# Four-bit feed-forward inputs of all eight batches built in the preceding stage, and the stages unrolled

### What is the reference?

```python
def fp4_quant_dequant(x):                       # blocks of 16 along the last dim
    scale = jnp.maximum(jnp.max(jnp.abs(xb), axis=-1, keepdims=True) / 6.0, 1e-12)
    idx = jnp.searchsorted(_MID, jnp.abs(xb / scale))
    q = _GRID[idx] * jnp.sign(xn) * scale       # grid 0, .5, 1, 1.5, 2, 3, 4, 6
def fp4_linear(x, w): return fp4_quant_dequant(x) @ fp4_quant_dequant(w).T
def _L1_ffn_ref(x, w_gate, w_up, w_down):       # w_gate, w_up: 352 x 128; w_down: 128 x 352
    h = silu(fp4_linear(x, w_gate)) * fp4_linear(x, w_up)
    return fp4_linear(h, w_down)
def _L1_attn_ref(x, Wq, Wk, Wv):                # one head of 128, causal over all 512 rows
    return softmax(mask(x @ Wq @ (x @ Wk).T / sqrt(128))) @ (x @ Wv)

x = x + 0.5 * _L0_ffn_ref(_layernorm(x), ...)   # moe0
x = x + _L0_attn_ref(_layernorm(x), ...)        # attn0
x = x + 0.5 * _L0_ffn_ref(_layernorm(x), ...)   # moe1
x = x + 0.5 * _L1_ffn_ref(_layernorm(x), ...)   # ffn0
x = x + _L1_attn_ref(_layernorm(x), ...)        # attn1
x = x + 0.5 * _L1_ffn_ref(_layernorm(x), ...)   # ffn1
```

### What does the change do?

The input of a feed-forward stage is made, batch by batch, in the stage ahead of it (moe1 for ffn0, attn1 for ffn1), with tiles of its own, and the transposed input of all eight batches is kept on chip. What follows too late for the stage ahead (batch 7 and the last copy of batch 6 in ffn0; batches 6 and 7 and the last copy of batch 5 in ffn1) is placed among the first units of the feed-forward stage. moe1, both feed-forward stages and attn1 are written out instead of looped. In attn1 the norm moves from VectorE to GpSimd and one step earlier, the statistics one step earlier, and the copy of K from VectorE to ScalarE. The next stage's statistics are taken later in a feed-forward stage, and its norm is on GpSimd. ffn0's first TensorE work waits for single semaphores of moe1, not for all of it.

```diff
--- before.py
+++ after.py
...
+        f_xT = [carve(S) for _ in range(NB)]
...
-        f_xT = [carve(S), sb("f_xT1", [P, S])[:, :]]
...
-        yn_pair = [yn, sb("yn1", [P, TPB, D])]
+        f_yn = sb("f_yn", [P, TPB, D])
+        f_mv = sb("f_mv", [P, TPB, 2])
+        f_st6 = sb("f_st6", [P, TPB, 6])
+        f_pow = sb("f_pow", [P, TPB])
+        f_rstd = sb("f_rstd", [P, TPB])
+        f_shift = sb("f_shift", [P, TPB])
...
+        def ln_norm_pool(pool, s, T, n):
+            pool.wait_ge(s["rstd"], T.of(1, n + 1))
+            pool.wait_ge(s["yT"], T.of(1, n))
+            wide = [P, TPB, D]
+            xs = x[:, T.tile(n):T.tile(n) + TPB, :]
+            nc.gpsimd.tensor_tensor(yn[:, :, :], xs, mv[:, :, 0:1].broadcast_to(wide), ALU.subtract).then_inc(s["nch"], 1)
+            pool.wait_ge(s["nch"], T.of(1, n + 1))
+            by = rstd[:, :].rearrange("p (t a) -> p t a", a=1).broadcast_to(wide)
...
+        def a_bn(dve, q, b, updated, count):
+            s, B = q[0], q[1] + b
+            dve.wait_ge(updated, count)
+            for t in range(TPB):
+                nc.vector.bn_stats(f_st6[:, t, :], x[:, b * TPB + t, :]).then_inc(s["dch"], 1)
...
+        def a_aggr(dve, q, b):
+            s, B = q[0], q[1] + b
+            for t in range(TPB):
+                dve.wait_ge(s["dch"], TPB * B + t + 1)
+                if t == 0:
+                    dve.wait_ge(s["rstd"], B)
+                nc.vector.bn_aggr(f_mv[:, t, :], f_st6[:, t, :]).then_inc(s["stat"], 1)
...
+        def a_rstd(pool, q, b):
+            s, B = q[0], q[1] + b
+            pool.wait_ge(s["stat"], TPB * (B + 1))
+            pool.wait_ge(s["yn"], TPB * B)
+            nc.gpsimd.tensor_scalar(f_pow[:, :], f_mv[:, :, 1], LN_EPS, None, ALU.add).then_inc(s["pch"], 1)
+            pool.wait_ge(s["pch"], XLINKS * B + 1)
+            nc.gpsimd.tensor_tensor(f_rstd[:, :], f_pow[:, :], minus_half[:, :], ALU.pow).then_inc(s["pch"], 1)
+            pool.wait_ge(s["pch"], XLINKS * B + 2)
+            nc.gpsimd.tensor_tensor(f_shift[:, :], f_mv[:, :, 0], f_rstd[:, :], ALU.mult).then_inc(s["pch"], 1)
+            pool.wait_ge(s["pch"], XLINKS * B + 3)
+            nc.gpsimd.tensor_tensor(f_shift[:, :], f_shift[:, :], minus_one[:, :], ALU.mult).then_inc(s["rstd"], 1)
...
+        def a_norm(act, q, b, tiles):
+            s, B = q[0], q[1] + b
+            if tiles[0] == 0:
+                act.wait_ge(s["rstd"], B + 1)
+                act.wait_ge(s["xq"], before((XSTEPS - 1) * (B - 1) + X_ACT, True))
+            for t in tiles:
+                nc.scalar.activation(f_yn[:, t, :], x[:, b * TPB + t, :], ACT.Identity, scale=f_rstd[:, t:t + 1],
+                                     bias=f_shift[:, t:t + 1]).then_inc(s["yn"], 1)
...
+        def a_step(eng, q, b, *ks):
+            s, B = q[0], q[1] + b
+            for k in ks:
+                if k:
+                    eng.wait_ge(s["xq"], (XSTEPS - 1) * B + k)
+                else:
+                    eng.wait_ge(s["yn"], TPB * (B + 1))
+                    eng.wait_ge(s["xf"], B)
+                if k == XSTEPS - 1:
+                    eng.wait_ge(s["yT"], B)
+                x_steps()[k]().then_inc(s["xf" if k == XSTEPS - 1 else "xq"], 1)
+
...
+        def a_transpose(pe, q, b, o):
+            s, B = q[0], q[1] + b
+            pe.wait_ge(s["xf"], B + 1)
+            pe.wait_ge(s["xT"], B)
+            for t in range(TPB):
+                last = nc.tensor.transpose(o[:, t * P:(t + 1) * P], f_x[:, t * P:(t + 1) * P], ident[:, :])
+            last.then_inc(s["yT"], 1)
+
+        def a_copy(act, q, b, o):
+            s, B = q[0], q[1] + b
+            act.wait_ge(s["yT"], B + 1)
+            nc.scalar.activation(f_xT[b], o[:, :], ACT.Copy).then_inc(s["xT"], 1)
...
-        def steps(eng, batches, body, base=0):
+        def steps(eng, batches, body, base=0, unroll=False):
 
             n = NB // batches
+            if unroll:
+                for i in range(n):
...
+        def moe_prepared(name, T, g):
+
+            if not ahead(name):
+                return []
+            at = [(2 * T.i + n, g - o) for n, o in ((-2, -CH), (-1, 0), (0, CH))]
+            return [(b, k) for b, k in at if b >= 0 and 0 <= k < 2 * CH]
...
+                    for b, k in prepared(T, g):
+                        if k == 5:
+                            a_bn(dve, fed(name), b, s["acc"], Turn(0, 2, base).of(1, b + 1))
+                        if k == 6:
+                            a_aggr(dve, fed(name), b)
+                        if k == 11:
+                            a_step(dve, fed(name), b, 0)
+                        if k == 12:
+                            a_step(dve, fed(name), b, 1, 2, 3)
+                        if k == 14:
+                            a_step(dve, fed(name), b, 6)
+                        if k == 15:
+                            a_step(dve, fed(name), b, 7)
...
+        def ffn_late(name):
+
+
+            tail = {0: ("bn",), 1: ("norm",), 3: ("steps",), 4: ("v", "mag"), 5: ("t",), 6: ("q",), 7: ("T",)}
+            plan = [(u, k, NB - 1) for u, ks in tail.items() for k in ks]
+            if feeder(name).startswith("moe"):
+                return plan + [(2, "T", NB - 2)]
+            mid = {0: ("steps",), 1: ("v", "mag"), 2: ("t",), 3: ("q",), 5: ("T",)}
+            shifted = {u + (2 if u else 0): ks for u, ks in tail.items()}
+            plan = [(u, k, NB - 1) for u, ks in shifted.items() for k in ks]
+            return [(2, "T", NB - 3)] + [(u, k, NB - 2) for u, ks in mid.items() for k in ks] + plan
 
         def ffn_vector(dve, name):
             s, base = M[name]
...
-                    if follows and t == 0:
-                        x_step(T, n, 0)
-                        x_step(T, n, 1)
-                        x_step(T, n, 2)
-                        x_step(T, n, 3)
...
+            for u in range(NU + 3):
+                late(u)
+                if u < NU:
+                    product(T, u)
+                    h_step(T, u, 1)
+                if 0 <= u - 1 < NU:
+                    h_step(T, u - 1, 7)
+                if u < NU:
+                    h_step(T, u, 2)
+                    h_step(T, u, 3)
+                    h_step(T, u, 4)
+                if 0 <= u - 1 < NU:
+                    h_step(T, u - 1, 8)
+                if 0 <= u - 3 < NU:
+                    add_out(T, u - 3)
+                if u == NU - 5 and following(name):
+                    dve.wait_ge(s["acc"], T.at(JF, UPB))
+                    ln_stats(dve, *following(name)[0:2], 0, TPB)
+            dve.wait_ge(s["acc"], T.at(JF, NU))
             nc.vector.engine_nop().then_inc(done[name], 1)
...
+                host, host_base = M[feeder(name)]
+                pe.wait_ge(host["t"], Turn(NPAIR, 2, host_base).at(G, 0))
+                pe.wait_ge(host["oT"], Turn(NPAIR, 2, host_base).at(2, 0))
+                pe.wait_ge(host["wT"], Turn(NPAIR, 2, host_base).at(2, 0))
+                moved = min(b for _, k, b in ffn_late(name) if k == "T")
+                pe.wait_ge(s["xT"], q[1] + moved)
+            else:
+                pe.wait_ge(after(name), 1)
+            for u in range(NU + 3):
+                if u < NU:
+                    gate_up(T, u)
+                if 0 <= u - 2 < NU:
+                    transpose_h(T, u - 2)
+                if u == 3 and feeder(name).startswith("moe"):
+                    pe.wait_ge(host["acc"], Turn(NPAIR, 2, host_base).of(1, 0))
+                if 0 <= u - 3 < NU:
+                    down(T, u - 3)
+                for at, k, b in ffn_late(name):
+                    if at == u and k == "T":
+                        a_transpose(pe, q, b, bank[7])
 
 
 
         J1 = 2 * TPB
...
+        def attn1_prepared(T, j):
+
+            if not ahead("attn1"):
+                return []
+            at = [(c, J1 * T.i + j - 7 - TPB * c) for c in range(NB)]
+            return [(c, k) for c, k in at if 0 <= k < 12]
...
+                    for b, k in attn1_prepared(T, j):
+                        if k == 1:
+                            a_bn(dve, fed("attn1"), b, s["acc"], TPB * (b + 1))
+                            a_aggr(dve, fed("attn1"), b)
+                        if k == 6:
+                            a_step(dve, fed("attn1"), b, 0, 1, 2, 3)
+                        if k == 8:
...
-                            if qt == 0:
-                                ln_norm(dve, s, T, n)
-                            if qt == 2:
-                                copy_k(T, n)
-                            if qt == 3:
-                                copy_v(T, n)
...
+            def copy_k(T, n):
+                act.wait_ge(s["pk"], T.of(1, n + 1))
+                nc.scalar.activation(a_k[n % 2], bank[6][:, :], ACT.Copy).then_inc(s["kc"], 1)
...
+                    if qt == 2 and J1 * T.i + j < (NB - 2) * TPB:
+                        ln_rstd(pool, s, T, n + 1)
+                    if j < J1 and qt == 3 and J1 * T.i + j < (NB - 2) * TPB:
```

(196 more changed lines are left out.)

166 lines of the change are left out of this document (47 added, 119 removed), and 2 rows, old and new, of the table kinds.

### Where does the old version spend its time?

How to read it: one execution, slowest core, us unless ns; L and a number is a source line. 1 busy time by engine, 2 the same in 40 slices (tenths; PEclk the granted TensorE clock), 3 DMA queues, 4 the chain that set the end, 5 groups by cost and what they waited for, 6 DMA issues and landing times. The chain is left out here.

```text
span 1445.0 us, 21862 instructions
## 1 busy us (share of the span) xinstructions
PE 1263.8 (87%) x5882; PEld 791.8 (55%) x5882; DVE 967.2 (67%) x2784; ACT 709.1 (49%) x1817; POOL 296.8 (21%) x343
## 2 busy tenths in 40 slices
PE   4999999799999999999999599999966668876665
PEld 3666665455555555555555366666545555654554
DVE  5566675567676767777776456666577865668884
ACT  3444444366666666666666244444444423444442
POOL 1000001112121212112111000000156541126663
PEclk8999999899999999999999899999968889997877
DMA  8222221000000000000000022222100000000002
GB/s 226 80 72 86 78 81 44 1 1 1 1 1 2 1 2 1 0 0 1 1 1 1 28 79 71 88 80 76 50 1 0 0 0 1 1 1 1 0 1 58
DMA packets 32403, 44.08 MB, mean 31 GB/s; under 512 B 3944, under 2 KB 14384, under 8 KB 32304
## 3 DMA queue, kind: packets, MB, share of 16 engines
q1 hardware_dynamic: 32304, 42.97, 9.8%
HBM read 40.60 MB, written 2.36 MB: 30 GB/s over the span
## 5 line engine op out<-in xcount | busy, mean ns | idle before, releaser
L1142 ACT ACTIVATE arena<-bank,nmax 128x512 f32<-128x512 f32 (+3 forms) x512 | 264.5, 530 | 195.0 <-DVE nmax L1038 195.0
L1038 DVE CUSTOM_DVE_ANT_0 bank<-bank,mask_kq 128x512 f32<-128x512 f32 (+3 forms) x512 | 238.7, 518 | 145.6 <-PE bank L918 145.3
L686 ACT ACTIVATE hbuf<-tbuf 128x512 f32<-128x512 f32 x256 | 161.2, 632 | 249.8 <-DVE tbuf L584 246.9
L584 DVE SCALAR_TENSOR_TENSOR tbuf<-bank,wb 128x512 f32<-128x512 f32 x256 | 175.2, 690 | 158.4 <-PE bank L790 142.6
L797 PE MATMUL bank<-hbuf,downT 128*128 128x512 f32 x512 | 262.6, 596 | 10.7 <-ACT hbuf L686 10.7
L788 PE MATMUL bank<-yT_hi,upT_hi 128*128 128x512 f32 x256 | 184.2, 720 | 1.7 <-DVE woT_lo L358 1.7
L918 PE MATMUL bank<-q,k 64*128 64x512 f32 (+3 forms) x1024 | 174.6, 459 | 11.2 <-DVE k L1030 7.1
L1201 POOL TENSOR_TENSOR vscaled<-arena,rinv 128x512 f32<-128x512 f32 x64 | 66.9, 1045 | 435.2 <-DVE rinv L1049 435.2
L927 PE MATMUL bank<-arena,vscaled 128*64 128x512 f32 (+3 forms) x1024 | 152.0, 439 | 0.3 <-issue 0.3
L918 PEld LDWEIGHTS bank<-q,k 64*128 64x128 f32 x1024 | 91.1, 187 | 95.4 <-ACT arena L1142 47.0
L427 POOL TENSOR_SCALAR rstd_pow<-mv 128x4 f32<-128x4 f32 x48 | 16.2, 338 | 547.5 <-DVE mv L394 545.6
(11 more groups left out here) (180 smaller groups left out, 2183.2 us busy)
## 6 DMA issues: line engine op xcount, KB each, us to landing
wb<-w_scratch SPq DMA_DIRECT2D x128, 256.0 KB, 3.1
out_dram<-x_res SPq DMA_DIRECT2D x1, 2048.0 KB, 8.7
arena<-in_L_attn_W_qkv_dram SPq DMA_DIRECT2D x3, 512.0 KB, 8.9
arena<-in_L_ffn_w_down_dram SPq DMA_DIRECT2D x1, 1024.0 KB, 7.5
arena<-in_L_attn_W_o_dram SPq DMA_DIRECT2D x1, 512.0 KB, 7.0
x_res<-in_L_attn_x_dram SPq DMA_DIRECT2D x1, 256.0 KB, 2.9
w_scratch<-wT SPq DMA_DIRECT2D x16, 16.0 KB, 1.4
arena<-in_L_ffn_w_down_dram SPq DMA_DIRECT2D x1, 176.0 KB, 3.3
```

Of the source, the lines that this page charges most:

```text
L584: nc.vector.scalar_tensor_tensor(tbuf[g % 3][:, :], bank[g % 3][:, :], 0.0, wb[g // CPE % WBR][:, :], ALU.max, ALU.mult).then_inc(s["t"], 1)
L686: nc.scalar.activation(hbuf[g % 3][:, :], tbuf[g % 3][:, :], ACT.Square).then_inc(s["h"], 1)
L1038: nc.vector.tensor_tensor_reduce(bank[c % 4][:, 0:w], bank[c % 4][:, 0:w], mask_kq[:, 0:w], -1.0, FAR, ALU.add, ALU.min, nmax[g % 2][:, m: ...
L1142: nc.scalar.activation(prob[g % 2][:, h, ROWS[kt]:ROWS[kt + 1]], bank[c % 4][:, 0:S - kt * P], ACT.Exp, scale=-1.0, bias=nmax[g % 2][:, m: ...
```

### How fast was the old version?

| | |
|---|---|
| median of 3 runs | 1450.83 us |
| the profiled execution | 1447.57 us, its span 1445.0 us |
| TensorE busy | 1263.8 us (87%) |
| VectorE busy | 967.2 us (67%) |
| ScalarE busy | 709.1 us (49%) |
| GpSimd busy | 296.8 us (21%) |

### What was expected?

The prediction took a GpSimd chain to bound the feed-forward period, with TensorE as second bound. From 1450.8 us it took 88 off the feed-forward stages and added 12 in moe1 and attn1: 1375 us, between 1350 and 1406.

### Did it help?

Run time went down by 4.7%.

The changed kernel takes 1381.5 us (median of 4 runs, 1377.9 to 1386.3) against 1450.4 us before it on the same chip; the ratio is 0.9527, with a 95% interval of 0.9490 to 0.9564. Its profiled execution, the longest of the four, took 1386.3 us with a span of 1384.3 us.

A forecast was written before the change was run, and what follows sets the result against it.

The forecast's parts named there:

- feed-forward term: Both feed-forward stages: 94 us less from shorter units, about 4 and 8 back, some 3 per stage saved; about 88 less.
- feeders' term: moe1 and attn1, which take in the moved input work: together 12 us more, 8 of it at full cost in moe1.
- a chain through GpSimd: Feed-forward stages: next batch's root, norm and rounding queue on GpSimd with the current two units, setting the 17.1 us period.
- 5.4 us per unit: Feed-forward stages after the change: TensorE's bound at clock 0.79, so 10.8 us per batch instead of 17.1.
- The late inputs: Batches prepared inside the feed-forward stages, one in the first and two in the second: give back about 4 and 8 us.
- The starts: Start of each feed-forward stage, without the wait for its first input: saves some 3 us per stage.
- the earlier norm: In attn1: together with the missing loop it gives something back; no size stated.
- The way to the other side: attn1: inserted steps hold up the softmax chain, 10 us more per batch; about 1455 us; chance of slower 0.03.

### Why was the prediction right in its direction and near in its sum, and which terms were wrong?

The forecast was 1375 us: 88 us less in the two feed-forward stages, 12 us more in the two stages that feed them. The measured time was 1381.5 us. In the profiled execution, of 1386.3 us, the feed-forward stages gave 62 us and the feeders cost 3.4; in another profile of the same kernel, of 1372.9 us, they gave 76 and cost 4.4. So the feed-forward term was 12 to 26 us too large and the feeders' term 8 us too large, and that the sum came within 7 us of the median is in part the luck of two errors of opposite sign.

**Main cause.** The kernel became faster because the statistics, norm, rounding and transposes of the next batch left the feed-forward period. With the loops written out and nothing moved, the ratio to the kernel before was 0.9991 (0.9971 to 1.0011) and a batch still took 17.2 to 17.5 us. With attn1's own rearrangement added (statistics a step earlier, norm on GpSimd, copy of K on ScalarE) it was 0.9882. Only with the inputs moved did it become 0.9527: that last step is worth some 51 us (0.0355 of 1450), and the gate products of each feed-forward stage then span 97 us instead of 125 or 126. The step also holds three small changes that were not tried alone: the statistics for the next stage later, its norm on GpSimd, and an earlier start of the first feed-forward stage. They bear on the starts and the last units of stages; outside the gate products the first feed-forward stage gave 4.7 us behind the last of them and 1.5 before the first. Part of the gain is clock: over the gate products of the two stages the granted clock was 0.76 and 0.78 before the change, 0.88 in both in the execution of 1386.3 us and 0.96 in both in that of 1372.9. How much of the 51 us that makes was not separated.

**The mechanism of the period (right that a queue set it, too narrow).** The prediction laid the 17.1 us on a chain through GpSimd with the input's work queued in it. That work was there, and its going shortened the period: in four batches of the kernel before, TensorE stood idle 12.1 us for GpSimd's last multiplication of the hidden values and 10.7 for that of the input. The second wait is gone. The first is not, which the prediction did not see: here are the hidden values' transposes before (69 us) and after (48 us), with TensorE's idle time behind the last bar.

```profile
L1439 PE MATMUL bank<-ident,arena 128*128 128x128 f32 x48 | 7.4, 296 | 12.1 <-POOL arena L285 12.1
L1517 PE MATMUL bank<-ident,arena 128*128 128x128 f32 x42 | 6.8, 303 | 9.4 <-POOL arena L290 9.4
```

VectorE gained too. Its two-input rounding step over 704 elements takes 0.88 us for one of the two units of a batch, and 1.73 for the other, which runs beside a multiplication of the input on GpSimd, as in this timeline of the kernel before:

```profile
1349.94 0.88 DVE L283 SCALAR_TENSOR_TENSOR arena<-arena 128x704 f32<-128x704 bf16 x1
...
1357.52 1.06 POOL L285 TENSOR_TENSOR arena<-arena,xscale 128x512 f32<-128x512 f32 x1
...
1357.59 1.73 DVE L283 SCALAR_TENSOR_TENSOR arena<-arena 128x704 f32<-128x704 bf16 x1
```

In the second half of the second feed-forward stage (line 288 of the changed kernel) the shortest and the median are 0.88 and the longest is 1.23:

```profile
L288 DVE SCALAR_TENSOR_TENSOR arena<-arena x8: 880/880/1234, 1310.4 to 1352.9; 128x704 f32<-128x704 bf16 x8
```

VectorE's slow step began 0.07 us after GpSimd's and ended 0.74 us after it, nearly a whole step later. That is 0.85 us of VectorE's time per batch; whether it lay on the path that set the 17.1 us was not tried. The Trainium skill, page "SBUF — State Buffer", section "SBUF: two separate sides", says that the two engines share a pair of ports, and that when VectorE's instruction has two inputs in SBUF and GpSimd's reads SBUF, the one that starts first holds the pair for its whole instruction; the trace agrees.

**The term that was mis-sized: 5.4 us per unit.** It was the larger of two bounds, the 4.85 us between the last two units and TensorE's 5.4 us at a clock of 0.79. The changed kernel took 6.4 us per unit in the profiled execution (96.6 us over 15) and 5.9 and 6.1 in the two stages of the 1372.9 us one. Neither number was the period, since a pair of adjacent units has one short gap, 4.85 us, and one long one, 6.6 or 8.25. I had read the short gap as what is left when no input is made. In the long gap TensorE stands idle at the hidden values' transposes until GpSimd's last multiplication of that unit is done, and the next gate product stands behind it in TensorE's list. With the transposes, copy, down product and addition moved one unit later, without any work taken out, every unit took 4.85 us late in the stage, VectorE was busy 38.9 of 40 us, TensorE no longer waited for GpSimd, and the kernel took 1358.4 us (ratio 0.9388). So 4.85 us is VectorE's own bound, and the wait in TensorE's list costs 1.7 us of a pair (11.45 against 9.71). The 5.4 us of TensorE at a clock of 0.79 was no bound either: in that stretch the granted clock was 1.00. ScalarE's copy and VectorE's addition moved with the transposes, so the share of each was not separated.

The wait also costs clock. Behind one of 2.06 us the down products took 2.53 us instead of 1.50 and the gate products 2.02 instead of 1.35, with a granted clock of 0.87 over the 13.10 us of the pair; behind one of 2.50 us in the next pair they kept full speed, at 1.00 and 11.45 us. Other waits of 2.50 us, in the first stage, were followed by slow gate products (2.45 us), so the length of the wait alone does not decide it. With three unused products in front of the transposes of three units per stage, the late pairs all took 11.45 us and the kernel 1371.6 us, beside 1379.8 without them; in an earlier comparison, not side by side, the gain was 0.2% and the intervals overlapped, so its size is not well known. The Trainium skill, page "TensorE: Matmul & The Clock Gate", section "Loop structure matters more than you think", says that whether matmuls stay warm is determined by the loop nest; the trace agrees, since moving the transposes by one unit later in the loop brought the granted clock late in the second stage from 0.89 to 1.00.

**The late inputs and the starts.** The prediction charged 12 us for the batches prepared inside the feed-forward stages. They were not tried alone. In the changed kernel they are hidden: the first ten units of the second stage took 6.3 us each (from 1261.1 to 1323.95 us), no more than those behind them. With everything one unit later, the first ten took 5.9 us each and the last five 4.8, some 11 us more for the ten, where 8 had been charged; how much of that is the stage's own start is open. The starts, put at 3 us per stage, gave 1.5 and 0.2.

**The feeders (12 us forecast, 3.4 measured).** moe1 grew by 3.2 us, where 8 had been charged: seven batches at 1.1 us, the price at a clock of 0.79. Six batches' transposes ran in it, at a granted clock of 0.99, and took 3.6 us, 0.6 us each; in attn1 they took 0.6 us too (2.5 us for four). attn1 looked unchanged, 83.5 and 83.7 us from the first to the last scores, but is not free: its own rearrangement alone shortened it to 70.0 us, and the moved input gave 13.7 us back. I had noted that the earlier norm would return something and had given it no size. What of the moved work attn1 waits for was not isolated: TensorE is busy 73.5 of 84.3 us, and no engine is full.

**The way to the other side,** attn1 longer by 10 us per batch, did not come: the moved input cost it 1.7 us per batch (13.7 over eight). Its price of 1455 us also held 12 us for moe1 alone, where the sum itself had 8.

### What carries over to other kernels?

When work is taken out of a period, read the long gap between units as well as the short one: an engine's in-order list can hold the next unit's first work behind a wait for the unit two back, and one unit more of distance was worth some 20 us here (0.0139 of 1450). A stage that absorbs moved work at no visible cost may have been given room in the same change; time that rearrangement alone. Price short matmuls by the clock of the stage they go to.

### What did the runs show of the hardware that was not expected?

- TensorE's granted clock fell behind a wait of 2.06 us and did not behind one of 2.50 us in the same stage (0.87 against 1.00 over the pairs of units), while another wait of 2.50 us, in the first feed-forward stage of the same execution, was followed by gate products of 2.45 us instead of 1.35. Executions of the changed kernel differ with it: 1372.9 us at a mean granted clock of 0.969, 1386.3 at 0.957, and the gate products of the two stages span 13 us less in the first.
- Three unused products, about 2 us of TensorE's time, in front of the transposes in three units of each feed-forward stage made the kernel 8 us shorter in one comparison (1379.8 to 1371.6 us) and 0.2%, within the intervals, in another. No slow product is seen behind a filled wait.
- VectorE's step with two inputs took 1.73 us instead of 0.88 beside a GpSimd multiplication of 1.06 us that had begun 0.07 us before it.
